# A fused graph-attention kernel: a band's sums leave PSUM through ScalarE, and the head's fused weights and bias are made in another order

## The chip, the cores and the metric

One Trainium2 chip, one core. The kernel is one program written with explicit semaphores: each engine (TensorE, VectorE, ScalarE, GpSimd, SyncE) has its own list of instructions in a fixed order, and waits stand in that list. The metric is the device time of one execution in microseconds (us).

## What is computed

`x` is 4096x256, `adj` a 4096x4096 matrix of 0 and 1. Two graph layers follow each other, each with a residual and a layer norm.

```
Wh = x @ W.T
sim = Wh @ Wh.T / (norms * norms.T + 1e-8)
alpha = softmax(where(adj > 0 or diagonal, sim, -inf), axis=1)
x1 = layernorm(x + alpha @ Wh)

agg = (adj @ x1) / max(deg, 1)
self_f, nb_f = x1 @ W_self + b_self, agg @ W_nb + b_nb
out = relu(concat(self_f, nb_f) @ W_comb + b_comb)
return layernorm(x1 + out)
```

## The kernel before

**The head (to about 92 us).** x comes in 8 groups of 512 rows; TensorE transposes and projects each (L439, L450), VectorE splits the normalised rows ("unit rows") into a high and a low fp16 half (`split_units`, L827 and L832), TensorE transposes these (`transpose_unit`, L463) and ScalarE copies them out of PSUM (`keep_unit`, L680). `W_self` and `W_nb` are multiplied into the two halves of `W_comb` once: TensorE makes the two fused weights M1 and M2 into PSUM banks 2 and 3 (L497) and the fused bias into bank 4 (L500); ScalarE copies the weights (L707, L708), VectorE adds the last bias (L900). Banks 2 and 3 are those of the second unit's scores, banks 4 to 7 those of the weighted sums, banks 6 and 7 also those of the transposed unit rows.

**The first layer (to 618 us).** It runs over 8 *bands* `s` of 512 rows (4 tiles of 128) of the result. A band has 4 *chunks* `c`, a chunk 4 *units* `k`, a unit 2 blocks of 128 columns of the 4096. Unit 0 has blocks 6 and 7, unit 3 blocks 0 and 1. Since the scores are symmetric, a block whose number is at least `s` is computed, and the others are read back: the exponentials of computed blocks are written to a tensor in DRAM (`kept_exps`, L321) and come back transposed (L310). So band 0 computes all units, band 7 only one block of unit 0, and its 7 others in a chunk come by transposing loads, 28 in the band.

For a computed unit TensorE makes the scores (`similarities`, L516, 6 matmuls of 512 columns a block), ScalarE takes the exponential in PSUM (L727) and its high half (cast, L736), VectorE subtracts for the low half (L943) and multiplies both by the mask (L967). For a block that was read back, VectorE only masks (L958). The mask is unpacked from words of bits (L861). Then TensorE makes the weighted sum (`attend`, L539, L541, L543: 24 matmuls) into `out_ps`, 4 tiles of 257 columns in banks 4 to 7; column 256 is the softmax's denominator. `attend` runs three units (LEAD = 3) behind the scores, so a band's last three weighted sums stand among the next band's first scores:

```
            def attend_behind(s, c, q):
                if q >= LEAD:
                    attend(s, c, q - LEAD)
                elif isinstance(c, int) and c == 0:
                    if s > 0:
                        attend(s - 1, NC - 1, q - LEAD + UNITS)
```

**The band's end.** The banks of `out_ps` are those of every band. `read_attention(s - 1)` stands in VectorE's list behind unit 1 of chunk 0 of band `s`: it waits until the last weighted sum of band `s - 1` is done (`attended`), takes the reciprocal of the denominators (L978), and for each tile divides and adds x into `mixed` (L984), with `attn_read` counted up a tile. The first weighted sum of band `s` waits on TensorE for `attn_read`, tile by tile. The moments (L991 to L1006) follow behind unit 2, the normalisation (L1012) behind unit 3; GpSimd takes the power in between.

**Traffic.** SyncE issues nearly all DMAs from one list: adjacency halves (L269, 64 of 1 MB, two buffers), transposing loads (L310), writes of `kept_exps`, and a transposing move of the packed mask words (L285). ScalarE turns each adjacency half into signs (`take_signs`, L690), two in a chunk up to band 6, in its list behind units 1 and 3; VectorE packs them (`pack_row`, L841 to L854). Before it overwrites a buffer of high halves, ScalarE's cast waits until the write to `kept_exps` from it has landed.

**The second layer (618 us to the end)** multiplies the masks with x1 (L584) and applies M1 and M2 (L609). While band 7 runs, ScalarE and VectorE split the normalised rows of earlier bands for it (L749, L1046); the first of these waits for band 6's normalisation.

## Time and profile before

| | |
|---|---|
| median of 3 runs | 897.44 us (897.37 to 898.01) |
| the profiled execution | 895.18 us, of which the span from first to last instruction is 893.2 |
| TensorE matmul busy | 848.8 us, 95% of the span |
| VectorE busy | 615.3 us, 69% |
| ScalarE busy | 341.9 us, 38% |
| mean granted clock of TensorE | 0.993 of full speed |
| DMA | 147.10 MB |

A wait is idle time of an engine in front of an instruction, put down to the instruction that released it. Matmuls overlap, so a busy TensorE still has room in it: a matmul of 257 columns is shown with 0.27 us and the next starts 0.11 later. The end of band `s - 1` is where the first weighted sum of band `s` would start, so it is read from that matmul's start and the idle time before it.

### The profile page before, as it was taken

The page shows a single profiled execution, that of the slowest core. Times are in us where ns is not written, and L with a number is a line of the kernel's source. Part 1 is how long each engine was busy: PE and PEld are TensorE (multiplying, and loading weights), DVE is VectorE, ACT ScalarE, POOL GpSimd, SP SyncE. Part 2 cuts the span into 40 slices and gives each one's busy share as a digit, 9 for nine tenths or more (in the row PEclk, how much of TensorE's full clock was granted, in tenths as well). Part 3 has the DMA queues.
Part 4 walks back from the last instruction along what each step waited for, and adds up shares of the span by engine and source line. Part 5 has one row for each costly group of instructions (what it writes and reads, how often), then busy time and mean ns, then how long its engine had stood idle before and what let it go on. Part 6 is the DMA issues. An engine that isn't in the chain of part 4 may idle for free.

```text
span 893.2 us, 14608 instructions
## 1 busy us (share of the span) xinstructions
PE 848.8 (95%) x5702; PEld 566.0 (63%) x5702; DVE 615.3 (69%) x1638; ACT 341.9 (38%) x400; POOL 29.0 (3%) x43
## 2 busy tenths in 40 slices
PE   6887999999999999989999999899999999999995
PEld 5774666666666767767777868687455455555553
DVE  2878867776697687777888788897465465464554
ACT  3998767556555546445454533121100000000000
POOL 1110000000000000000000000000000000000000
PEclk9999999999999999999999999999999999999998
DMA  7862999876788799989999999990211011011000
GB/s 261 265 208 86 277 336 298 237 211 186 212 210 230 189 232 244 234 225 230 258 256 270 240 237 205 175 186 4 39 34 45 27 25 48 24 34 38 24 25 23
DMA packets 229012, 147.10 MB, mean 165 GB/s; under 512 B 149712, under 2 KB 220752, under 8 KB 220752
## 3 DMA queue, kind: packets, MB, share of 16 engines
q1 hardware_dynamic: 226880, 144.74, 63.2%
q10 hardware_dynamic: 2064, 1.44, 0.5%
q8 instruction: 44, 0.72, 0.3%
q14 instruction: 24, 0.20, 0.1%
HBM read 76.94 MB, written 33.55 MB: 124 GB/s over the span
## 4 chain that ended last, share of the span: by engine, by line
issue 89%; DVE 4%; PE 3%; ACT 2%; DMA 1%; POOL 1%; SPq 0%; POOLq 0%; DVEq 0%; ACTq 0%
PE ps L450 1%; DVE values L912 1%; ACT square_junk L672 1%; ACT edges L690 1%; ACT similar L680 1%; DVE mask L832 1%; PE ps L439 1%; DMA Ph<-in_L_gnn_W_dram 1%; DVE exps_split L943 1%; DMA exps_split<-in_x_dram 0%; PE ps L497 0%; DVE mask L827 0%; DVE Ph L967 0%; DVE Pl L967 0%; PE ps L463 0%
## 5 line engine op out<-in xcount | busy, mean ns | idle before, releaser
L539 PE MATMUL ps<-values,Ph 128*128 128x257 f16 x1024 | 280.6, 274 | 10.9 <-DVE mixed L984 10.9
L541 PE MATMUL ps<-values,Ph 128*128 128x256 f16 x1024 | 281.4, 275 | 0.0
L543 PE MATMUL ps<-values,Pl 128*128 128x257 f16 x1024 | 279.8, 273 | 0.0
L584 PE MATMUL ps<-mask,values 128*128 128x512 f16 x1024 | 223.6, 379 | 0.4 <-DVE mask L861 0.4
L516 PE MATMUL ps<-similar 128*128 128x512 f16 x864 | 199.4, 379 | 6.5 <-DVE exps_split L943 4.5
L584 PEld LDWEIGHTS ps<-mask,values 128*128 128x128 f16 x1024 | 100.1, 98 | 118.2 <-DVE mask L861 0.9
L861 DVE TENSOR_SCALAR mask<-words 128x512 uint16<-128x512 uint16 x512 | 126.7, 288 | 53.7 <-PE ps L584 53.1
L727 ACT ACTIVATE ps<-ps,exp_bias 128x1024 f32<-128x1024 f32 (+1 forms) x80 | 80.2, 1002 | 198.8 <-PE ps L516 198.7
L943 DVE TENSOR_TENSOR exps_split<-ps,exps_split 128x1024 f16<-128x1024 f32 (+1 forms) x80 | 89.2, 1115 | 87.8 <-ACT exps_split L736 87.4
L516 PEld LDWEIGHTS ps<-similar 128*128 128x128 f16 x864 | 83.8, 98 | 93.6 <-DVE exps_split L943 6.2
L690 ACT ACTIVATE edges<-adj_in,minus_half 128x2048 uint8<-128x2048 int32 x64 | 128.6, 2009 | 25.0 <-DMA adj_in<-in_adj_dram 25.0
L539 PEld LDWEIGHTS ps<-values,Ph 128*128 128x128 f16 x1024 | 99.2, 97 | 37.3 <-issue 9.2
L541 PEld LDWEIGHTS ps<-values,Ph 128*128 128x128 f16 x1024 | 99.6, 97 | 21.6
L543 PEld LDWEIGHTS ps<-values,Pl 128*128 128x128 f16 x1024 | 101.3, 99 | 13.5
L792 ACT ACTIVATE similar<-ps 128x512 f16<-128x512 f32 x8 | 4.8, 597 | 244.8 <-PE ps L584 244.8
L736 ACT CAST exps_split<-ps 128x1024 f16<-128x1024 f32 (+1 forms) x80 | 74.2, 927 | 13.5 <-DMA kept_exps<-exps_split 10.7
L967 DVE TENSOR_TENSOR Ph<-exps_split,mask 128x1024 f16<-128x1024 f16 (+1 forms) x80 | 51.0, 638 | 8.4
L958 DVE TENSOR_TENSOR Ph<-mirror_in,mask 128x512 f16<-128x512 f16 x112 | 47.2, 421 | 12.0 <-DMA mirror_in<-kept_exps 9.2
L967 DVE TENSOR_TENSOR Pl<-exps_split,mask 128x1024 f16<-128x1024 f16 (+1 forms) x80 | 50.5, 631 | 0.0
L958 DVE TENSOR_TENSOR Pl<-mirror_in,mask 128x512 f16<-128x512 f16 x112 | 46.9, 418 | 0.0
L609 PE MATMUL ps<-adj_in,similar 128*128 128x256 f16 x384 | 44.5, 273 | 1.5 <-DVE similar L1138 1.5
L609 PEld LDWEIGHTS ps<-adj_in,similar 128*128 128x128 f16 x384 | 37.5, 98 | 9.2 <-issue 1.7
(106 smaller groups left out, 471.1 us busy)
## 6 DMA issues: line engine op xcount, KB each, us to landing
adj_in<-in_adj_dram SPq DMA_DIRECT2D x64, 1024.0 KB, 6.2
kept_exps<-exps_split SPq DMA_DIRECT2D x112, 256.0 KB, 3.1
X<-in_x_dram SPq DMA_DIRECT2D x4, 1024.0 KB, 9.0
out_dram<-similar SPq DMA_DIRECT2D x8, 512.0 KB, 2.9
exps_split<-in_x_dram SPq DMA_DIRECT2D x4, 512.0 KB, 4.5
mirror_in<-in_x_dram SPq DMA_DIRECT2D x4, 512.0 KB, 6.7
mirror_in<-kept_exps SPq DMA_TRANSPOSE x112, 4.3
similar<-values SPq DMA_TRANSPOSE x64, 2.4
```

The lines of the kernel that those rows point to most:

```text
L516: last = nc.tensor.matmul(sim_ps[k % 2][:, kk * SW:(kk + 1) * SW], similar[:, hj, d, ds(jb * P, P)], similar[:, hi, d, s * SW:(s + 1) * SW ...
L539: nc.tensor.matmul(out_ps[:, t, 0:D + 1], hi, row[:, 0:D + 1], start=first and kk == 0, stop=False, skip_group_check=True)
L541: nc.tensor.matmul(out_ps[:, t, 0:D], hi, row[:, LOW:LOW + D], start=False, stop=False, skip_group_check=True)
L543: last = nc.tensor.matmul(out_ps[:, t, 0:D + 1], lo, row[:, 0:D + 1], start=False, stop=end and kk == 1, skip_group_check=True)
L584: last = nc.tensor.matmul(ps[:, k, :], x1s[:, ds(jb, 1), at:at + P].rearrange("p o n -> p (o n)"), mask16[:, b, :], start=first and b == 0 ...
L609: last = nc.tensor.matmul(out, operand[:, ho, k, t * P:(t + 1) * P], Ms[:, m, hm, k, :], start=(i == 0), stop=(i == len(terms) - 1))
L690: nc.scalar.activation(edges[:, tile % 2, r * HALF:(r + 1) * HALF], adj_in[:, r, :], ACT.Sign, bias=minus_half[:, 0:1], accum_out=degree[: ...
L727: nc.scalar.activation(z, z, ACT.Exp, bias=exp_bias[:], scale=1.0 / SIM_SCALE ** 2).then_inc(exps, 1)
L861: return nc.vector.tensor_scalar(dst, w, abs(14 - n), 0x4000, ALU.logical_shift_left if n <= 14 else ALU.logical_shift_right, ALU.bitwise_and)
L943: nc.vector.tensor_tensor(out=split[:, :, 1, :], in0=z, in1=split[:, :, 0, :], op=ALU.subtract).then_inc(lows, 1)
L958: last = nc.vector.tensor_tensor(out=dst[:, k, kk, :], in0=mirror_in[:, k, kk, h, :], in1=mask16[:, 2 * pair_of(k) + kk, :], op=ALU.mult)
L967: last = nc.vector.tensor_tensor(out=dst[:, k, kks[0]:2, :].rearrange("p k (t n) -> p (k t) n", n=P), in0=split[:, :, h, :], in1=m, op=ALU ...
```

## The change

- **The head.** TensorE makes M1, transposes the last unit rows, makes M2, and starts the scores; the bias is summed behind the second unit's scores. ScalarE copies M1, the unit rows, M2. VectorE adds the last bias behind the masks of the first unit; the first weighted sum waits for it (`bias_done`), as bank 4 is its own.
- **The band's end.** The last weighted sum of a band and the first of the next go tile by tile (both blocks of tile 0, then of tile 1, ...), where each went through all four tiles for one block and then for the other. A finished tile is told of (`tile_summed`). In bands 1 to 7, behind unit 2 of chunk 0, ScalarE copies each of the last band's four tiles into a new tensor `sums` in SBUF, with `attn_read` counted up a copy. VectorE reads `sums` instead of PSUM, behind unit 3; the moments follow behind unit 0 of chunk 1, the normalisation behind unit 1. The last band's sums are still read from PSUM by VectorE.

```diff
-            pe.wait_ge(bc_done, 1)
-            for i, wT in enumerate((wselfT, wnbT)):
...
-            last.then_inc(fused, 1)
-
+            def fuse_weights(i, wT):
...
+            pe.wait_ge(wc_in, 16 * 6)
+            fuse_weights(0, wselfT)
             transpose_unit(NS - 1)
+            fuse_weights(1, wnbT)
...
+                in_turn = [(kk, t) for kk in range(2) for t in range(SUB)]
+                by_row = [(kk, t) for t in range(SUB) for kk in range(2)]
+                for kk, t in by_row if first or end else in_turn:
...
+                    if end and kk == 1 and t < SUB - 1:
+                        last.then_inc(tile_summed, 1)
                 last.then_inc(attended, 1)
...
                         similarities(s, c, q)
+                        if s == 0 and c == 0 and q == 1:
+                            sum_bias()
+                        if s == 0 and c == 0 and q == LEAD:
+
+                            pe.wait_ge(bias_done, 1)
                         attend_behind(s, c, q)
...
             act.wait_ge(fused, 1)
-            nc.scalar.copy(M1[:, :, :], ps[:, 2, :].rearrange("p (k d) -> p k d", k=KD))
+            nc.scalar.copy(M1[:, :, :], ps[:, 2, :].rearrange("p (k d) -> p k d", k=KD)).then_inc(fused_copied, 1)
+            keep_unit(NS - 1)
+            act.wait_ge(fused, 2)
             nc.scalar.copy(M2[:, :, :], ps[:, 3, :].rearrange("p (k d) -> p k d", k=KD)).then_inc(fused_copied, 1)
-            keep_unit(NS - 1)
...
+            def copy_sums(s):
+
+                since(act, mixed_done, SUB * s)
+                for t in range(SUB):
+                    if t < SUB - 1:
+                        act.wait_ge(tile_summed, (SUB - 1) * s + t + 1)
+                    else:
+                        act.wait_ge(attended, UPS * (s + 1))
+                    nc.scalar.copy(sums[:, t, :], out_ps[:, t, 0:D + 1]).then_inc(attn_read, 1)
+
             def iteration(s, c):
                 for k in range(UNITS):
                     unit_exps(s, c, k)
+                    if s > 0 and c == 0 and k == LEAD - 1:
+                        copy_sums(s - 1)
...
-                dve.wait_ge(attended, UPS * (s + 1))
+                if s < NS - 1:
+                    dve.wait_ge(attn_read, SUB * (s + 1))
+                else:
+                    dve.wait_ge(attended, UPS * NS)
+                source = sums if s < NS - 1 else out_ps
...
                     unit_mask(s, c, k)
+                    if s == 0 and c == 0 and k == 0:
+                        dve.wait_ge(fused, 2)
+                        dve.wait_ge(bias_summed, 1)
+                        nc.vector.tensor_tensor(out=bias[:], in0=ps[:, 4, 0:D], in1=bcomb_in,
+                                                op=ALU.add).then_inc(bias_done, 1)
...
-                    if finish and s > 0 and k == LEAD - 2:
+                    if s > 0 and (c, k) == (0, UNITS - 1):
                         read_attention(s - 1)
-                    if finish and s > 0 and k == UNITS - 2:
-                        dve.wait_ge(attn_read, SUB * s)
+                    if s > 0 and (c, k) == (1, 0):
+                        dve.wait_ge(mixed_done, SUB * s)
                         moments_of(mixed_tile, s - 1)
-                    if finish and s > 0 and k == UNITS - 1:
+                    if s > 0 and (c, k) == (1, 1):
                         normalise(x_tile(s - 1), mixed_tile, s - 1)
```

TensorE's list in the head, before (`wselfT` and `wnbT` lie in the tensor Pl, `W_comb` in `mixed`, the unit rows in `mask`):

```order
L490 MATMUL ps<-diag_max,ones 128x128
L497 MATMUL ps<-mixed,Pl 128x256 x8
L500 MATMUL ps<-mixed,Pl 128x256 x4
L463 MATMUL ps<-ident,mask 128x128 x16
L516 MATMUL ps<-similar 128x512 x48
```

and now:

```order
L493 MATMUL ps<-diag_max,ones 128x128
L499 MATMUL ps<-mixed,Pl 128x256 x4
L466 MATMUL ps<-ident,mask 128x128 x16
L499 MATMUL ps<-mixed,Pl 128x256 x4
L526 MATMUL ps<-similar 128x512 x24
L507 MATMUL ps<-mixed,Pl 128x256 x4
L526 MATMUL ps<-similar 128x512 x24
```

The transposes moved ahead of the second weight, the bias behind two units of scores.

ScalarE's list at the end of band 2 (units 1 and 2 of band 3, chunk 0; `edges` is a sign), before:

```order
L690 ACTIVATE edges,degree<-adj_in,minus_half 128x2048 [waits adj_ready1]
L727 ACTIVATE ps<-ps,exp_bias 128x512 [waits sims]
L736 CAST exps_split<-ps 128x4x128 [waits kept_done6,kept_done7,masked,exps]
L690 ACTIVATE edges,degree<-adj_in,minus_half 128x2048 [waits rows_packed,adj_ready0]
L727 ACTIVATE ps<-ps,exp_bias 128x1024 [waits sims]
```

and now:

```order
L708 ACTIVATE edges,degree<-adj_in,minus_half 128x2048 [waits adj_ready1]
L746 ACTIVATE ps<-ps,exp_bias 128x512 [waits sims]
L755 CAST exps_split<-ps 128x4x128 [waits kept_done6,kept_done7,masked,exps]
L766 COPY sums<-ps 128x257 [waits tile_summed,mixed_done]
L766 COPY sums<-ps 128x257 [waits tile_summed] x2
L766 COPY sums<-ps 128x257 [waits attended]
L708 ACTIVATE edges,degree<-adj_in,minus_half 128x2048 [waits rows_packed,adj_ready0]
L746 ACTIVATE ps<-ps,exp_bias 128x1024 [waits sims]
```

The four copies stand behind the cast of unit 2, and the sign of unit 3 behind the copies.

VectorE's list at the end of band 4 (from the packing behind unit 1 of band 5, chunk 0, on), before:

```order
L854 SCALAR_TENSOR_TENSOR row_words<-edges 128x256
L978 RECIPROCAL rsum<-ps 128x4
L980 TENSOR_SCALAR rsum<-rsum,big 128x4
L984 SCALAR_TENSOR_TENSOR mixed<-ps,rsum,X 128x256 x4
L861 TENSOR_SCALAR mask<-words 128x512 x2
L958 TENSOR_TENSOR Ph<-mirror_in,mask 128x512
```

and now:

```order
L885 SCALAR_TENSOR_TENSOR row_words<-edges 128x256
L892 TENSOR_SCALAR mask<-words 128x512 x2
L985 TENSOR_TENSOR Ph<-mirror_in,mask 128x512
L985 TENSOR_TENSOR Pl<-mirror_in,mask 128x512
L985 TENSOR_TENSOR Ph<-mirror_in,mask 128x512
L985 TENSOR_TENSOR Pl<-mirror_in,mask 128x512
L892 TENSOR_SCALAR mask<-words 128x512 x2
L985 TENSOR_TENSOR Ph<-mirror_in,mask 128x512
L985 TENSOR_TENSOR Pl<-mirror_in,mask 128x512
L985 TENSOR_TENSOR Ph<-mirror_in,mask 128x512
L985 TENSOR_TENSOR Pl<-mirror_in,mask 128x512
L1009 RECIPROCAL rsum<-sums 128x4
```

The reading of the sums moved behind units 2 and 3, and has `sums` for its source.

## Rows read from the trace of the kernel before

**Rows 1.** Waits, whole span: engine, line, releaser: us, times, longest.

```profile
ACT edges L690 <- DMA adj_in<-in_adj_dram: 25.0, 8, 8.8
PE ps L539 <- DVE mixed L984: 10.9, 6, 3.3
```

**Rows 2.** Timeline of the head: start, us, engine, line, operation; idle before, releaser.

```profile
64.02 3.62 PE L497 MATMUL ps<-mixed,Pl 128*128 128x256 f32 x16
...
65.18 1.67 DVE L832 SCALAR_TENSOR_TENSOR mask<-X,rnorm,mask 128x256 f16<-128x256 f32 x4
...
69.21 1.06 PE L463 MATMUL ps<-ident,mask 128*128 128x128 f16 x16
...
69.41 0.42 DVE L900 TENSOR_TENSOR bias<-ps,Ph 128x256 f32<-128x256 f32 x1 [0.51 <-PE ps L500]
...
69.89 0.59 ACT L708 COPY M<-ps 128x512 f32<-128x512 f32 x1
70.36 1.89 ACT L680 COPY similar<-ps 128x2048 f16<-128x2048 f16 x1
72.12 3.25 ACT L713 ACTIVATE values<-X,big 128x1024 f16<-128x1024 f32 x3
...
72.31 5.35 PE L516 MATMUL ps<-similar 128*128 128x512 f16 x24 [2.04 <-ACT similar L680]
...
78.70 2.76 PE L516 MATMUL ps<-similar 128*128 128x512 f16 x12 [1.04 <-DVE exps_split L943]
...
84.03 2.76 PE L516 MATMUL ps<-similar 128*128 128x512 f16 x12 [2.57 <-DVE exps_split L943]
```

**Rows 3.** Groups by form, VectorE's low half for the second layer: busy, mean ns.

```profile
L1046 DVE SCALAR_TENSOR_TENSOR values<-X,values 128x1792 f16<-128x1792 f32 x4 | 8.1, 2023 | 0.5 <-ACT values L749 0.5
```

**Rows 4.** Timeline of TensorE, first matmul of bands 2, 3, 4 and 7.

```profile
248.93 0.27 PE L539 MATMUL ps<-values,Ph 128*128 128x257 f16 x1 [1.15 <-DVE mixed L984]
...
322.61 0.27 PE L539 MATMUL ps<-values,Ph 128*128 128x257 f16 x1 [1.17 <-DVE mixed L984]
...
392.27 0.27 PE L539 MATMUL ps<-values,Ph 128*128 128x257 f16 x1 [2.46 <-DVE mixed L984]
...
570.63 0.37 PE L539 MATMUL ps<-values,Ph 128*128 128x257 f16 x1 [3.25 <-DVE mixed L984]
```

**Rows 5.** Timeline of ScalarE at the ends into bands 3 and 4.

```profile
322.03 0.59 ACT L736 CAST exps_split<-ps 128x512 f16<-128x512 f32 x1 [2.43 <-DMA kept_exps<-exps_split]
322.52 2.00 ACT L690 ACTIVATE edges<-adj_in,minus_half 128x2048 uint8<-128x2048 int32 x1
...
388.60 1.99 ACT L690 ACTIVATE edges<-adj_in,minus_half 128x2048 uint8<-128x2048 int32 x1
```

**Rows 6.** Windows: us, busy by engine (PE, PEld, DVE, ACT, POOL), PEclk, DMA share, GB/s.

```profile
392.91:396.32 3.41, 3.41 (x18) 2.38 (x17) 3.38 (x11) 0.00 (x0) 0.00 (x0) 0.50 0.17 51
```

**Rows 7.** Windows by stretch: bands 4 to 6, and band 7.

```profile
391.00:443.00 52.00, 50.73 (x376) 37.20 (x377) 40.30 (x105) 24.55 (x24) 1.01 (x1) 0.97 0.92 230
443.00:542.00 99.00, 96.15 (x766) 73.61 (x763) 81.74 (x232) 44.48 (x47) 2.01 (x2) 1.00 1.13 255
...
570.00:618.00 48.00, 47.37 (x399) 39.52 (x400) 41.95 (x128) 8.84 (x9) 1.01 (x1) 0.96 0.72 130
```

**Rows 8.** Timeline of SyncE, the transposing loads of band 7.

```profile
562.50 39.23 SPq L310 DMA_TRANSPOSE mirror_in<-kept_exps  x28
```

**Rows 9.** The page's DMA issues: count, median us from issue to landing.

```profile
mirror_in<-kept_exps SPq DMA_TRANSPOSE x112, 4.3
```

**Rows 10.** Timeline of VectorE at the end into band 7.

```profile
569.53 0.17 DVE L978 RECIPROCAL rsum<-ps 128x4 f32<-128x4 f32 x1
...
571.58 0.48 DVE L861 TENSOR_SCALAR mask<-words 128x512 uint16<-128x512 uint16 x2
...
573.45 1.40 DVE L991 BATCH_NORM_STATS2 stats<-mixed 128x6 f32<-128x256 f32 x4
...
578.83 0.49 DVE L861 TENSOR_SCALAR mask<-words 128x512 uint16<-128x512 uint16 x2
...
581.44 0.49 DVE L861 TENSOR_SCALAR mask<-words 128x512 uint16<-128x512 uint16 x2
```

More of the change, by code:

```diff
@@ L82, in gnn_kernel @@
         mixed = sb("mixed", [P, SUB, D], f32)
+        sums = sb("sums", [P, SUB, D + 1], f32)
         minus_half = sb("minus_half", [P, SUB], f32)
@@ L490, in _, with sum_bias @@
             nc.tensor.matmul(ps[:, 5, 0:P], ones32[:], diag_max[:], start=True, stop=True).then_inc(max_spread, 1)
[L492 to L494 removed]
+            def fuse_weights(i, wT):
                 for kd in range(KD):
                     for km in range(KD):
[L497 to L502 removed]
+                        last = nc.tensor.matmul(ps[:, 2 + i, kd * D:(kd + 1) * D], wT[:, km, kd * P:(kd + 1) * P],
+                                                wcomb_in[:, KD * i + km, :], start=(km == 0), stop=(km == KD - 1))
+                last.then_inc(fused, 1)
+            def sum_bias():
+                pe.wait_ge(bc_done, 1)
+                for k in range(2 * KD):
+                    last = nc.tensor.matmul(ps[:, 4, 0:D], bcast[:, k, :], wcomb_in[:, k, :],
+                                            start=(k == 0), stop=(k == 2 * KD - 1))
+                last.then_inc(bias_summed, 1)
+            pe.wait_ge(wc_in, 16 * 6)
+            fuse_weights(0, wselfT)
             transpose_unit(NS - 1)
+            fuse_weights(1, wnbT)
             def similarities(s, c, k):
@@ L898, in _ @@
             pack_row(SUB - 1)
-            dve.wait_ge(fused, 1)
-            nc.vector.tensor_tensor(out=bias[:], in0=ps[:, 4, 0:D], in1=bcomb_in, op=ALU.add).then_inc(
-                fused_copied, 1)
             dve.wait_ge(scale_done, 1)
```

49 lines of the change are left out of this document (21 added, 28 removed).

## The prediction

> **What bounds the kernel now.** I read the page first, then the waits of the whole span, then the timeline of the two places that the change touches, and the clock and the DMA shares last. On the page TensorE is the busiest engine by far, so an edit is worth what it does to TensorE's idle time, unless it slows another engine so much that TensorE waits anew. In the waits the largest idle sum of TensorE inside the program stands in front of the first weighted sum of a band, 10.9 us in 6 waits, released by VectorE's reading of the last band's sums [rows 1]. From about 96 us to the end of band 7 at 618 us TensorE's matmuls show no other wait of more than 0.3 us, so time taken out of these six comes out of the end, provided that masks, exponentials and transfers can come sooner too. Whether they can is the open question: the same table has ScalarE waiting 25.0 us for adjacency blocks [rows 1].
>
> The profiled execution took 895.18 us (span 893.2 and 2.0 around it); the median of the three runs is 897.44. I make the sum in the profiled execution and take it off the median. About 0.2%, 1.8 us, is what a measurement of this kernel can tell from no change.
>
> **Part 1, the head.** Before, TensorE makes both fused weights and the bias, and only at 69.21 transposes the last unit rows, which were ready at 66.85 (65.18 + 1.67); ScalarE's copy of them runs from 70.36 to 72.25, and the first scores start behind it at 72.31 [rows 2]. The 16 instructions of the fused weights take 3.62, so one weight, or the bias, takes 1.8. Now: the first weight from 64.02 to 65.8, transposes from 66.9 to 68.0 (1.06), ScalarE's copy from 68.05 to 69.95 (1.89), meanwhile the second weight until 69.8 and then its copy, 0.59, until about 70.45 (the next instruction on ScalarE starts some 0.1 before the end). The first scores come at 70.0 in place of 72.31, but ScalarE's high values at 70.45 in place of 72.12, and this 1.67 is what counts: the first exponential stands behind them on ScalarE. The bias sum, 1.8, now lies behind the second scores, from 75.3 (70.0 + 5.35 - 0.1) to 77.1. There TensorE would wait for VectorE's low halves until 77.03 (78.70 - 1.67 [rows 2]), so it costs nothing; without that cover it costs 1.8. The bias add, 0.42, moves into VectorE's chain between the first masks and the next low values, and that chain releases the fourth scores, for which TensorE waits 2.57 [rows 2]. Net **1.25 us earlier** (1.67 - 0.42), with bounds 0 and 2.3.
>
> **Part 2, the band ends.** Seven times ScalarE now makes four copies of 128x257 out of PSUM. No such row exists. A copy of 512 columns takes 0.59, the copy of 2048 takes 1.89 [rows 2]: 0.85 ns a column and 0.16 us fixed, so 0.38 us for 257; the bounds are 0.22 (nothing fixed) and 0.59. From the end of ScalarE's copy at 72.25 to TensorE's scores at 72.31 it takes 0.06 [rows 2]. The weighted sum that ends a band now goes tile by tile, so three copies run under it, and the fourth tile is wanted only 18 matmuls into the next sum. TensorE's wait is thus (ScalarE free + 0.38 + 0.06 - end of the band), or none; the end of a band is TensorE's start less its wait [rows 4].
>
> - Into band 1 TensorE has no wait, and gets none.
> - Into band 2 (1.15): the unit's scores end one weighted sum (2.6) before the band does; exponential and cast of 1024 columns take two times 1.03 by the rate above, so ScalarE is free 0.5 before the end. Some 0.1 stays: **gain 1.05**.
> - Into band 3 (1.17, end 321.44): ScalarE's cast waits 2.43 for an earlier write to DRAM, and ScalarE is free at 322.52, where its next instruction started [rows 5]. Copy and handover give 322.96; TensorE started at 322.61. **Loss 0.35.**
> - Into band 4 (2.46, end 389.81): ScalarE was free at 388.60, where it began the sign that now stands behind the copies [rows 5]. The wait goes. Behind it the granted clock was 0.50, the 1.2 GHz level, for 3.41 us [rows 6], which cost half of that, 1.7. It goes too: **gain 4.16**.
> - Into bands 5 and 6 (10.9 less the four others, 2.87 together): ScalarE has fewer exponentials to make, so these waits go at this place.
> - Into band 7 (3.25): ScalarE has nothing to do. A second dip follows this wait: the clock averages 0.96 over the 48 us of band 7 [rows 7], which is 1.9 lost. **5.1 freed.**
>
> The 28 copies, 10.6 us, lie in ScalarE's idle time. VectorE's read, moments and normalisation come up to a chunk later, with the same work.
>
> **Part 3, what is late next.** From 391 to 443 us the DMA share is 0.92, from 443 to 542 it is 1.13 [rows 7], so in bands 5 and 6 the transfers are at their limit, and ScalarE waits for adjacency. What TensorE has gained by band 4 (1.25 + 1.05 - 0.35 + 4.16 = 6.1) I let the transfers follow, since they still have 8% of 52 us, 4.2, to spare until 443. What is freed into bands 5 and 6 I count at **0**: TensorE comes to band 6's masks sooner, the transfers do not, and the wait moves there. Bounds 0 and 2.87.
>
> In band 7 the 28 transposing loads take 39.23 us to issue from 562.50 on, 1.40 each [rows 8], and land 4.3 later by the median [rows 9]. The seventh, which completes unit 3, lands at 562.5 + 8.4 + 4.3 = 575.2. VectorE filled this time with the read (569.53 to 571.58, 2.05), the moments and the normalisation (573.45 to 578.83, less a unit's 1.87: 3.5) [rows 10]. Now it waits, has unit 3 masked at 576.0, reads for 2.05 and masks the next unit for 2.6 (578.83 to 581.44 [rows 10]): 580.65. TensorE is free from 567.4 (570.63 - 3.25); the 16 weighted sums take 47.4 less 1.9 of clock and 18 score matmuls of 0.22 [rows 2, 7], 2.6 each; four of them and scores of 1.3 bring it to 579.1: 1.5 are waited again. In the chunk after that VectorE has 2.6 + 3 times 1.87 + 3.5 and a low half of the second layer, 2.0 [rows 3], 13.7 in all, against TensorE's 11.7: 2.0 more. **Net gain 1.6** of 5.1, bounds 0 and 5.1.
>
> Sum: 6.1 + 0 + 1.6 = 7.7 us. That makes 887.5 of the profiled 895.18, and 897.44 - 7.7 = **889.7 us** as a median.
>
> On the transfers the Trainium skill speaks otherwise. Its page "DMA: Bandwidth & Descriptors", section "Where 436 GB/s comes from", says that for transfers between HBM and SBUF a limit of about 358 GB/s binds. The stretch from 443 to 542 us moved 255 GB/s [rows 7], so by that rule the transfers have room there, the two waits into bands 5 and 6 stay gone, and the time is the first rival's. The share of 1.13 in the same row speaks against it; I go by the share, and the rule keeps a chance.
>
> **Rivals.**
> - *The transfers keep up.* All that is freed stays: 6.1 + 2.87 and 1.6 to 5.1, that is 10.6 to 14.1, 886.8 to 883.3 us. For: before the band end into 7 TensorE never waits for a mask, so there is some reserve. Against: the share of 1.13. This is what the Trainium skill's limit would give. Chance 0.19.
> - *The transfers take band 4's gain too.* They cannot follow by 4.16; the head, bands 2 and 3 and band 7 remain: 1.25 + 1.05 - 0.35 + 1.6 = 3.55, 893.9 us. For: the share is already 0.92 before 443. Chance 0.19.
> - *Slower: ScalarE stands behind a transfer when the band ends.* In ScalarE's order the copies come behind a cast that waits for a DRAM write and a sign that waits for adjacency. If at the ends into bands 3 to 6 the transfer is as late as at band 3, each costs 2.43 + 0.44 = 2.9, and 1.7 of clock as behind the wait of 2.46: 18.4, against 1.17 + 4.16 + 2.87 = 8.2 before, less 1.25 + 1.05 + 1.6 elsewhere: 6.3 slower, 903.7 us. It decides from where ScalarE gets free less than 0.44 before the end. For: the 25.0 us of adjacency waits. Against: into band 4 ScalarE was free 1.2 us before the end [rows 4, 5]. Chance 0.05.
> - *The change does not do what it says.* Each wait only changes its releaser, from VectorE's read to ScalarE's copy, at the old length; about 1 us at the head is left, 896.4 us. Chance 0.05.
>
> **How the numbers follow.** The forecast has the remaining 0.52; 889.7 is its value. Faster by over 0.2%: 0.52 + 0.19 + 0.16 (of the second rival's 0.19) = 0.87; within 0.2%: 0.03 + 0.05 = 0.08; slower 0.05. The range goes from 885.0, inside the first rival, to 895.0, beyond the second; outside lie part of the first, the third and the fourth, some 0.17.
>
> **What would show it.** Right: TensorE no longer waits for the read of the sums into bands 2, 4, 5, 6 and 7, and waits some 1.5 into band 3, released by ScalarE's copy; first scores near 70.0 and ScalarE's high values near 70.45; no stretch at clock 0.50 near 392; new waits of TensorE for masks, about 3 us in band 6 and 3.5 in band 7, behind transposing loads or VectorE's moved steps. Wrong: no waits in band 6 (first rival), waits for masks already in band 4 or 5 (second), waits of over 2.4 us for ScalarE's copies (third).

## The result, and the profile after

| | before | after |
|---|---|---|
| median | 897.73 us (4 runs, 897.37 to 899.33) | 884.62 us (4 runs, 883.81 to 885.66) |
| ratio | | 0.985 (0.9834 to 0.9866) |
| the profiled execution | 895.18 us, span 893.2 | 883.81 us, span 881.9 |
| the same pair once more (e5) | 896.44 us (8 runs) | 886.30 us (4 runs), ratio 0.9885 (0.9857 to 0.9914) |

The ratios, here and below, leave out runs that took over 1.5% more than the fastest of their kernel; only e11 has such runs, two.

The change takes 13.1 us off in the first comparison and 10.1 in the other. The forecast was 889.7, a gain of 7.7, with a range that ends at 885.0; the first comparison lies 0.4 under that end. Between the two profiled executions stand 11.4 us, not 13.1: the profiled execution of the kernel before was 2.55 under its median, that of the kernel after 0.8 under its own. This difference turns out to belong to the explanation. And 1.8 of the 11.4 lie ahead of the first place that the change touches: TensorE's matmul on `diag_max` starts at 63.73 before and at 61.92 after, behind the same instructions. In the profiles below it starts anywhere from 61.92 to 65.19.

**Waits after, whole span** (engine, line, releaser: us, times, longest):

```profile
ACT edges L708 <- DMA adj_in<-in_adj_dram: 25.7, 8, 7.2
...
ACT exps_split L755 <- DMA kept_exps<-exps_split: 14.0, 9, 2.5
DVE Ph L985 <- DMA mirror_in<-kept_exps: 12.7, 9, 4.4
...
ACT sums L766 <- PE ps L554: 5.5, 12, 2.6
```

and the group of the first matmuls of a tile, with its idle time by releaser, and the group of the copies (busy, mean ns of one, idle before):

```profile
L550 PE MATMUL ps<-values,Ph 128*128 128x257 f16 x1024 | 279.1, 273 | 5.5 <-DVE Pl L994 3.2 <-DVE Pl L985 1.4 <-ACT sums L766 0.9
...
L766 ACT COPY sums<-ps 128x257 f32<-128x257 f32 x28 | 9.5, 386 | 5.5 <-PE ps L554 5.5
```

Where 10.9 us stood behind VectorE's read of the sums [rows 1], 0.9 stand behind ScalarE's copies, and 4.6 have come up behind masks (L994, L985). ScalarE now waits for TensorE's sums (5.5) more than TensorE for ScalarE's copies. A copy of 128x257 took 386 ns; the forecast had 0.38 us. In this profile the one place where a copy is waited for is the end into band 3, as forecast, behind the cast that waits for a DRAM write. ScalarE there:

```profile
317.09 0.59 ACT L755 CAST exps_split<-ps 128x512 f16<-128x512 f32 x1 [1.76 <-DMA kept_exps<-exps_split]
317.57 1.22 ACT L766 COPY sums<-ps 128x257 f32<-128x257 f32 x4
```

and TensorE:

```profile
318.10 0.27 PE L550 MATMUL ps<-values,Ph 128*128 128x257 f16 x1 [0.92 <-ACT sums L766]
```

**Head after**, timeline (start, us, engine, line, operation; idle before, releaser), to be read beside [rows 2]:

```profile
61.92 0.46 PE L493 MATMUL ps<-diag_max,ones 128*128 128x128 f32 x2 [1.88 <-ACT X L693]
...
62.22 2.79 PE L499 MATMUL ps<-mixed,Pl 128*128 128x256 f32 x8
...
65.11 1.70 PE L466 MATMUL ps<-ident,mask 128*128 128x128 f16 x16
...
66.64 1.95 PE L499 MATMUL ps<-mixed,Pl 128*128 128x256 f32 x8
...
66.85 1.87 ACT L698 COPY similar<-ps 128x2048 f16<-128x2048 f16 x1 [1.22 <-PE ps L466]
...
68.77 5.35 PE L526 MATMUL ps<-similar 128*128 128x512 f16 x24 [0.18 <-ACT similar L698]
69.11 3.23 ACT L732 ACTIVATE values<-X,big 128x1024 f16<-128x1024 f32 x3
...
73.96 1.89 PE L507 MATMUL ps<-mixed,Pl 128*128 128x256 f32 x8
...
76.94 0.42 DVE L1062 TENSOR_TENSOR bias<-ps,Ph 128x256 f32<-128x256 f32 x1
...
81.34 2.76 PE L526 MATMUL ps<-similar 128*128 128x512 f16 x12 [2.90 <-DVE exps_split L970]
```

The wait of 2.04 in front of the first scores has become 0.18, the bias sum (1.89) costs nothing, the bias add took the 0.42 of before, and the fourth scores wait 2.90 in place of 2.57. Counted from the matmul on `diag_max`, the first weighted sum comes at 22.02 (83.94 - 61.92) in place of 22.90 (86.63 - 63.73). That is a gain of 0.88, and it contains a stretch of low clock that the profile of before did not have here: the first row of the next view. Its other rows are bands 4 to 6, and band 7 (windows: us, busy of PE, PEld, DVE, ACT, POOL, PEclk, DMA share, GB/s; the share is the time of all packets over that of 16 engines, so it can pass 1):

```profile
63.06:66.47 3.41, 3.31 (x19) 2.38 (x18) 3.31 (x10) 1.07 (x2) 1.14 (x2) 0.50 0.18 70
...
391.00:443.00 52.00, 52.00 (x400) 38.59 (x398) 42.46 (x107) 27.40 (x28) 1.01 (x1) 1.00 0.99 253
443.00:532.00 89.00, 86.46 (x698) 67.37 (x696) 74.63 (x214) 44.05 (x51) 2.02 (x2) 1.00 1.12 258
558.00:607.00 49.00, 46.91 (x405) 38.76 (x404) 44.03 (x136) 9.11 (x10) 1.01 (x1) 1.00 0.85 138
```

Near 392 and 570, where before ran at 0.50, the clock stays at 1.00. The DMA share before 443 rose from 0.92 to 0.99, the transfers did follow there, and behind 443 it is 1.12, where TensorE waits for band 6's masks. Its waits for masks, two in band 6 and three in band 7:

```profile
518.43 0.28 PE L550 MATMUL ps<-values,Ph 128*128 128x257 f16 x1 [1.49 <-DVE Pl L994]
527.54 0.28 PE L550 MATMUL ps<-values,Ph 128*128 128x257 f16 x1 [1.05 <-DVE Pl L985]
...
570.88 0.28 PE L550 MATMUL ps<-values,Ph 128*128 128x257 f16 x1 [0.80 <-DVE Pl L994]
578.14 0.28 PE L550 MATMUL ps<-values,Ph 128*128 128x257 f16 x1 [0.35 <-DVE Pl L985]
584.56 0.28 PE L550 MATMUL ps<-values,Ph 128*128 128x257 f16 x1 [0.94 <-DVE Pl L994]
```

They are 2.54 and 2.09 us. The expectations of e4 and e8 name them with other times and somewhat longer; the text goes by these rows.

### The profile page after: what moved, and what is told of

It reads as the page before. It is cut to its first block, busy times and chain, and to the rows that moved or that the text cites. A ratio compares the mean times of both kernels' runs of the same rounds, so it can differ in the third digit from the quotient of the medians.

```text
span 881.9 us, 14642 instructions
## 1 busy us (share of the span) xinstructions
PE 844.9 (96%) x5702; PEld 564.7 (64%) x5702; DVE 615.2 (70%) x1638; ACT 351.1 (40%) x428; POOL 29.1 (3%) x43
## 2 busy tenths in 40 slices
DMA packets 229012, 147.10 MB, mean 167 GB/s; under 512 B 149712, under 2 KB 220752, under 8 KB 220752
## 4 chain that ended last, share of the span: by engine, by line
issue 89%; DVE 4%; ACT 4%; PE 2%; DMA 1%; POOL 1%; SPq 0%; POOLq 0%; DVEq 0%; ACTq 0%
ACT edges L708 1%; ACT similar L698 1%; DVE values L939 1%; ACT square_junk L690 1%; PE ps L453 1%; DVE exps_split L970 1%; DMA exps_split<-in_x_dram 1%; DMA Ph<-in_L_gnn_W_dram 0%; DVE mask L863 0%; PE ps L442 0%; DVE Pl L994 0%; DVE mask L858 0%; DVE Ph L994 0%; POOL rstd L417 0%; POOL rnorm L400 0%
## 5 line engine op out<-in xcount | busy, mean ns | idle before, releaser
L985 DVE TENSOR_TENSOR Ph<-mirror_in,mask 128x512 f16<-128x512 f16 x112 | 47.2, 422 | 14.9 <-DMA mirror_in<-kept_exps 12.7
L994 DVE TENSOR_TENSOR Ph<-exps_split,mask 128x1024 f16<-128x1024 f16 (+1 forms) x80 | 51.0, 638 | 8.8 <-DVE exps_split L970 0.5
L994 DVE TENSOR_TENSOR Pl<-exps_split,mask 128x1024 f16<-128x1024 f16 (+1 forms) x80 | 50.6, 632 | 0.0
L985 DVE TENSOR_TENSOR Pl<-mirror_in,mask 128x512 f16<-128x512 f16 x112 | 46.9, 419 | 0.0
```

The costliest lines, as they stand in the source:

```text
L985: last = nc.vector.tensor_tensor(out=dst[:, k, kk, :], in0=mirror_in[:, k, kk, h, :], in1=mask16[:, 2 * pair_of(k) + kk, :], op=ALU.mult)
L994: last = nc.vector.tensor_tensor(out=dst[:, k, kks[0]:2, :].rearrange("p k (t n) -> p (k t) n", n=P), in0=split[:, :, h, :], in1=m, op=ALU ...
```

## The experiments

First theory after the result (e1 to e4): the forecast's steps make 9.5 of the 11.4 us between the two profiles, the head 0.9 of them, and the rest is how executions of one kernel differ. Rivals: the head is worth more, or the band ends took 2 us more in typical executions. From e5 on the theory is that the head is worth more in most executions than in the one that was profiled. All runs of the table below are read at the same three marks of TensorE: the matmul on `diag_max` (**start**), the first weighted sum (the **head** is the time between the two), and the first matmul of the second layer (the **middle**, from the first weighted sum to there). From the last mark to the end every profile shows 274.9 us, so start + head + middle + 274.9 is the span.

| profile of | start | head | middle | stretches of 3.41 at 0.50 in head / middle |
|---|---|---|---|---|
| before | 63.73 | 22.90 | 531.73 | 0 / 2 |
| before, e1 | 63.65 | 27.56 | 525.60 | 3 / 0 |
| before, e12 | 64.07 | 25.95 | 528.16 | 2 / 1 |
| ends only, e3 (old head) | 65.01 | 27.01 | 521.76 | 3 / 0 |
| before, filled, e6 | 62.17 | 22.90 | 527.92 | 0 / 1 |
| head only, e2 | 65.19 | 23.06 | 528.62 | 1 / 1 |
| after | 61.92 | 22.02 | 523.05 | 1 / 0 |
| after, e5 | 63.70 | 21.88 | 523.39 | 1 / 1 |
| read early, e4 | 64.13 | 21.89 | 522.80 | 1 / 1 |
| after, filled, e7 | 63.92 | 21.37 | 522.70 | 0 / 1 |
| late adjacency halved, e8 | 62.71 | 23.15 | 515.87 | 2 / 0 |
| early adjacency, e9 | 63.53 | 21.89 | 516.93 | 1 / 0 |
| early and filled, e10 | 63.50 | 21.37 | 516.25 | 0 / 0 |
| adjacency from ScalarE, e11 | 64.19 | 22.98 | 526.36 | 1 / 1 |

(Two stretches may follow each other without a gap, as in e1 below; the low stretch at the very end of every program is left out.)

**e1, the kernel before once more.**

> The kernel before, unchanged, run and profiled once more. Of the 13.1 us that the change gained, 11.4 stand between the two profiled executions, and there the profiled execution of the kernel before was 2.3 us under its median. Theory: the forecast's own steps account for 9.5 us, and the rest is how executions of one kernel differ: start-up (the matmul on diag_max ran at 63.73 before and 61.92 after the change) and stretches of low clock. Then this profile, if it is near 897.4, shows the further 2 us as a later start-up or another stretch at 0.50, with the same waits at the same band ends as in the first profile. Rival: a typical execution of the kernel before loses the 2.3 us in waits at band ends or for masks, which the change removes; then the band ends into bands 4 to 7 show over 12 us of waits and lost clock, where the first profile showed 8.6 of waits and about 3.6 of clock. Time: 897.4, ratio 1.000 within 0.002.

896.93 us (10 runs), ratio 0.9993 (0.9971 to 1.0015). TensorE in the head of this execution:

```profile
63.65 0.77 PE L490 MATMUL ps<-diag_max,ones 128*128 128x128 f32 x2 [1.87 <-ACT X L675]
64.21 6.40 PE L497 MATMUL ps<-mixed,Pl 128*128 128x256 f32 x16
...
75.27 5.35 PE L516 MATMUL ps<-similar 128*128 128x512 f16 x24 [2.04 <-ACT similar L680]
81.67 2.76 PE L516 MATMUL ps<-similar 128*128 128x512 f16 x12 [1.05 <-DVE exps_split L943]
87.00 4.38 PE L516 MATMUL ps<-similar 128*128 128x512 f16 x12 [2.56 <-DVE exps_split L943]
91.21 0.27 PE L539 MATMUL ps<-values,Ph 128*128 128x257 f16 x1
```

and windows of it:

```profile
63.65:91.21 27.56, 21.91 (x90) 12.80 (x91) 19.94 (x36) 20.37 (x20) 1.69 (x3) 0.83 0.26 79
63.00:69.83 6.83, 6.18 (x16) 5.05 (x17) 5.12 (x15) 2.27 (x2) 2.34 (x3) 0.50 0.32 131
86.89:90.31 3.42, 3.31 (x8) 1.19 (x9) 3.32 (x5) 3.39 (x4) 0.00 (x0) 0.50 0.76 189
```

The waits are those of the first profile [rows 2]: 2.04, 1.05 and 2.56. What is longer is the work at 0.50: the fused weights 6.40 in place of 3.62, the fourth scores 4.38 in place of 2.76. Both low stretches begin inside waits: at 63.00 in the 1.87 in front of the matmul on `diag_max`, and at 86.89 in the 2.56 in front of the fourth scores. The head is 4.7 longer than in the profile that the forecast used, with the same program. The rival expected over 12 us of waits and lost clock into bands 4 to 7; here there is no low clock in the middle at all, so it falls for this execution. Of the band ends five wait as in the first profile, to 0.02, but the one into band 7, where the first profile shows 3.25 [rows 4], waits 1.42:

```profile
570.50 0.27 PE L539 MATMUL ps<-values,Ph 128*128 128x257 f16 x1 [1.42 <-DVE mixed L984]
```

So the theory's "same waits" hold at five ends of six, and the first profile lost less in the head than this one, and more behind it. The mean clocks are 0.993 in the first profile, 0.991 in this one, and 0.989 as the median of the 19 timed runs of before that stood beside e1 to e4. They do not explain all: this execution has the lower clock of the two profiled ones and the shorter span (891.7 against 893.2).

**e2, the head alone.** Edit: the first part of the diff and its ScalarE and VectorE counterparts, nothing at the band ends.

> The kernel before with the head's edit alone: M1, transposes, M2, the bias behind the second scores. Theory (the forecast's Part 1, as measured after the change): the first weighted sum comes 0.9 us earlier, counted from the matmul on diag_max, and all of it reaches the end: -0.9, 896.5 us, with bounds -1.3 and 0. Rival A: the head is worth 2.3 or more, and is the step that was undersized: 895.1 or less. Rival B: what the head gains is lost at the waits into bands 2 and 3 or at the masks: 897.4.

893.05 us against 897.99, ratio 0.9946 (0.9924 to 0.9967): 4.9 less, between 3.0 and 6.8. Rival A holds, the theory's 0.9 falls. The median clock rose from 0.989 to 0.992. In its profile the first scores come 6.21 behind the matmul on `diag_max`, and one low stretch remains, in the fourth scores.

**e3, the ends alone.** Edit: the change without the head's part.

> The change without the head's edit: only the four copies of a band's sums, the tile order of a band's last and first weighted sums, and VectorE's later read. Theory: it takes off what the traces show of the band ends, 1.4 + 0.1 + 4.3 + 0.6 + 2.1 = 8.5 us, and the 2 us by which typical executions of the kernel before are longer than the profiled one if these belong to the band ends: 886.5 to 889 us. Rival A: the parts do not add, and without the head's gain the transfers are less late, so the ends alone give nearly the whole 13.1: 884.5 to 885.5. Rival B: 7 or less (890.4 or more), so that the head is worth 5.

889.12 us, ratio 0.9908 (0.9877 to 0.994): by the ratio 8.3 less, between 5.4 and 11.0; the medians lie 8.9 apart. The profile shows the old head at 27.01 with three low stretches. The theory's 8.5 lies in the interval; its time (up to 889.0) is passed by 0.1. Rival A falls. Rival B (7 or less) lies in part inside the interval, and its head of 5 is what e2 measured. With e2 the parts make 4.9 + 8.3 = 13.2, against 13.1 and 10.1 for the whole change; the intervals are too wide to show that they add closer than that.

**e4, VectorE's read one unit earlier.**

```diff
-                    if s > 0 and (c, k) == (0, UNITS - 1):
+                    if s > 0 and (c, k) == (0, UNITS - 2):
                         read_attention(s - 1)
-                    if s > 0 and (c, k) == (1, 0):
+                    if s > 0 and (c, k) == (0, UNITS - 1):
...
-                    if s > 0 and (c, k) == (1, 1):
+                    if s > 0 and (c, k) == (1, 0):
```

> The changed kernel, with VectorE's read of the sums behind unit 2 of chunk 0 in place of unit 3, the moments behind unit 3, the normalisation behind unit 0 of chunk 1; ScalarE's copies stay. Theory: of the 2.6 us that TensorE now waits for masks in band 7 (0.96 at 569.8, 0.51 at 577.5, 1.10 at 583.4), the last two stand behind the read and the moments that moved later, so they go (1.6), the first stays: 883.0 us against 884.6. Rival A: these waits are the transposing loads' and stay, so no change, 884.6. Rival B: the read now stands in front of unit 3's masks before the copies are done, in every band, and costs up to 0.5 a band: 886 to 888.

885.32 us, ratio 0.986 (0.9825 to 0.9895), not to be told from the change. In its waits:

```profile
PE ps L550 <- DVE Pl L994: 3.5, 3, 2.0
...
PE ps L550 <- DVE Pl L985: 0.7, 1, 0.7
```

The waits for masks changed places (4.2 in 4, where after had 4.6 in 5) and stayed; those in band 7 went from 0.80, 0.35 and 0.94 to 0.72 and 2.01. The theory falls: with VectorE's steps earlier the waits come earlier, and their sum in band 7 does not fall. That these steps have no part in them is not shown.

**e5, the change once more.**

> The changed kernel, unchanged, run and profiled once more, beside the kernel before on the same chip. Theory: the head is the step that was undersized. From the matmul on diag_max to the first weighted sum the kernel before took 22.9 in the profile that the forecast was made from, where no stretch at 0.50 fell into the head, but 27.6 in the second profile of the same kernel and 27.0 with its old head in the run of the ends alone, where 10.24 us at 0.50 did; the new head took 22.0, 23.1 and 21.9, with 3.41 us at 0.50 each time. Then here again 21.5 to 23.5, and a mean clock of 0.993 to 0.995 against 0.989 before. Rival: the stretches fall anywhere by chance, and the new head too shows 26 or more in some executions. Time: 884.6, within 1.

886.30 us (885.27 to 887.58), 10.1 under the 896.44 of before in the same comparison, and higher than the expected 884.6 by 1.7. The head took 21.88. Its waits for masks are 4.3 in three, and this time a copy is waited for into band 6 (0.66) and not into band 3. In the seven profiles of the new head without added matmuls it takes 21.88 to 23.15 with one or two low stretches; the old head took 22.90, 25.95, 27.01 and 27.56. That the new head would not show 26 is so in these seven; the rival falls.

**e6, the old head, filled.**

```diff
+            def fill(out, n):
+                for i in range(n):
+                    nc.tensor.matmul(out, ident16[:], similar[:, 0, 0, 0:out.shape[-1]], start=True, stop=True)
...
+            pe.wait_ge(ut_copied, 1)
+            fill(ps[:, 0, :], 6)
             pe.wait_ge(max_laid, 1)
...
+                    fill(ps[:, 0, :], 7)
                     pe.wait_ge(ut_copied, NS)
...
+                        if s == 0 and c == 0 and q in (2, 3):
+                            fill(ps[:, 5, P:512], 4 if q == 2 else 10)
                         similarities(s, c, q)
```

> The kernel before, with 27 matmuls added that compute nothing that is used, put where TensorE waits in the head: 6 in front of the matmul on diag_max (wait 1.87), 7 in front of the first scores (2.04), 4 in front of the third (1.05), 10 in front of the fourth (2.57). Theory: the old head's loss is low clock behind these waits; with TensorE at work through them the stretches at 0.50 in the head go or get fewer, the head takes 22.9 to 24, and the mean clock rises from 0.989 to 0.992 or more: 893 to 895.5 against 897.6. Rival A: the stretches do not hang on these waits: 10 us at 0.50 stay in the head, and the added matmuls, which take twice as long there, make it 897 to 899. Rival B: the head gets shorter, but bands 5 to 7 give it back, as the transfers set the time there: 896.5 to 897.6 with a mean clock of 0.992.

891.25 us against 896.44, ratio 0.9945 (0.9924 to 0.9966): 4.9 less, between 3.0 and 6.8, more than expected, with nothing of the change in it. The median clock rose from 0.991 to 0.995. TensorE in its head:

```profile
60.14 1.46 PE L469 MATMUL ps<-similar,ident 128*128 128x512 f16 x6
62.17 0.46 PE L496 MATMUL ps<-diag_max,ones 128*128 128x128 f32 x2 [0.57 <-ACT X L684]
62.46 3.62 PE L503 MATMUL ps<-mixed,Pl 128*128 128x256 f32 x16
...
68.54 1.67 PE L469 MATMUL ps<-similar,ident 128*128 128x512 f16 x7
70.75 5.35 PE L522 MATMUL ps<-similar 128*128 128x512 f16 x24 [0.53 <-ACT similar L689]
...
82.47 2.76 PE L522 MATMUL ps<-similar 128*128 128x512 f16 x12 [0.94 <-DVE exps_split L952]
85.07 0.27 PE L545 MATMUL ps<-values,Ph 128*128 128x257 f16 x1
```

and the window of it:

```profile
62.17:85.07 22.90, 21.04 (x112) 12.17 (x112) 18.33 (x33) 18.75 (x19) 1.70 (x3) 1.00 0.26 83
```

The fused weights take 3.62 and the fourth scores 2.76 again, and the head 22.90 (85.07 - 62.17), to the hundredth that of the first profile. So the added matmuls cost nothing and save nothing of the work, and the clock is at 1.00 through it. By itself that profile could be chance, as the first profile of before shows the same head without them. But the three profiles with added matmuls (e6, e7, e10) have no low stretch in the head, where ten of the eleven others have one to three, and the times say the same. Both rivals fall.

**e7, the new head, filled** (6 in front of the matmul on `diag_max`, 12 in front of the fourth scores).

> The changed kernel with 18 such matmuls: 6 in front of the matmul on diag_max (wait 1.88), 12 in front of the fourth scores (2.90). Theory: the one stretch of 3.41 at 0.50 that the new head shows goes, which is worth the 0.5 to 0.65 by which its first scores come later than without one (6.85 and 6.72 behind the matmul on diag_max, against 6.21): 883.5 to 884.3. Rival: it stays, 884.6, or the matmuls delay the M1 work by up to 0.5: 885.1.

884.15 us (882.25 to 889.83), ratio 0.9871 (0.9818 to 0.9924), against 886.30 for the change on the same chip: the times alone do not tell them apart. The profile does: 21.37 for the head in place of 21.88, no low stretch in it, median clock 0.996 against 0.9935. TensorE waits here in front of the transposes:

```profile
67.10 1.07 PE L466 MATMUL ps<-ident,mask 128*128 128x128 f16 x16 [1.00 <-DVE mask L871]
```

In the profile of after this wait is not there: the first weight, at 0.50, fills it. So one stretch at 0.50 on the first weight costs the new head 0.5 us and not 1.7.

**e8, late adjacency halved.**

```diff
+                width = HALF // 2 if tile >= 24 else HALF
-                sp.dma_start(adj_in[:, r, :],
-                             adj[ds(tile * P, P), r * HALF:(r + 1) * HALF]).then_inc(adj_ready[r], 16)
+                sp.dma_start(adj_in[:, r, 0:width],
+                             adj[ds(tile * P, P), r * HALF:r * HALF + width]).then_inc(adj_ready[r], 16)
```

> The changed kernel, with only the first half of the columns of each adjacency load from tile 24 on (0.5 MB in place of 1 MB each, 16 loads); what stands in the other half of the buffer is an earlier tile's, so the masks of those rows are in part another tile's. Theory (the forecast's Part 3): the waits of TensorE for masks in band 6 (1.65 and 1.21) stand behind adjacency blocks and transposing loads that the transfers deliver late; with less to move they go: 2.5 to 3 less, 881.6 to 882.1 against 884.6. Rival A: the waits in band 6 come from VectorE's moved read or its packing: 884 to 885. Rival B: with the band 6 waits gone, TensorE waits as much more in band 7 for the transposing loads, which hang on band 6's end: 883.5 to 884.5.

What the run leaves out is half the columns of the late adjacency, so its output is not that of the kernel; its lists of instructions are those of the change, with 16 shorter loads. 880.28 us (878.39 to 883.40), ratio 0.9827 (0.9793 to 0.9862): 6.0 under the change on the same chip, twice what was expected, though its head fell on two low stretches. Its waits, and its window of bands 5 and 6:

```profile
DVE Ph L986 <- DMA mirror_in<-kept_exps: 4.0, 6, 1.8
...
ACT edges L709 <- DMA adj_in<-in_adj_dram: 3.9, 2, 3.2
```

```profile
443.00:532.00 89.00, 89.00 (x724) 70.07 (x722) 78.98 (x226) 46.18 (x54) 2.01 (x2) 1.00 1.00 205
```

TensorE is busy for all of the 89 us, and there is no wait for a mask left in band 6 nor in band 7, although VectorE's order is that of the change. Both rivals fall, and with them a part of the forecast: the waits of band 7 go with the late transfers, with VectorE's sum of work unchanged.

**e9, the same loads earlier.**

```diff
-    return min(PROLOGUE + (n + min(AHEAD, AHEAD * n // UPS)) // 2, 2 * NT)
+    return min(PROLOGUE + (n + min(AHEAD, AHEAD * n // UPS)) * 9 // 16, 2 * NT)
```

> The changed kernel, with the adjacency halves due at 9/16 a unit in place of 1/2: the same 64 loads, signs and packings, the last of them some 13 units sooner, in band 5 in place of band 6. Theory: with half of the late adjacency left away the kernel took 880.3 and showed no wait for masks from band 4 on, so what the transfers take back is about 6 us, and it comes from how much there is to move between 440 and 532 us; spread over the bands before, which have DMA shares of 0.6 to 0.8, it is 3 to 5 less: 881.5 to 883.5 against 886.3 on that chip. Rival A: the earlier bands are as full, the waits move there: 885 to 888. Rival B: more signs and packings a band delay ScalarE's exponentials or VectorE's masks in bands 1 to 4: 887 or more.

879.54 us (878.64 to 881.88), ratio 0.9828 (0.9792 to 0.9864), about 2 under the expected range (1.1 of it may be the chip's: before took 895.32 beside this run and 896.44 beside e5); the middle took 516.93, as with half the late bytes.

```profile
443.00:532.00 89.00, 89.00 (x723) 70.09 (x722) 76.66 (x222) 36.21 (x44) 2.02 (x2) 1.00 0.99 222
```

No byte was saved; 36 GB/s of them moved out of the stretch (258 to 222), and the waits for masks went. Both rivals fall.

**e10, earlier loads and the filled head.**

> The earlier adjacency of the run before, with the 18 matmuls in the head's two waits. Theory: the two add: 1 to 2 less than the earlier adjacency alone, 880 to 882. Rival: an earlier start of the bands meets later transfers, so that they do not add: the same as the earlier adjacency alone.

878.46 us (877.78 to 880.90), ratio 0.9819 (0.9783 to 0.9854). The profile has no low stretch ahead of the last one, head 21.37, middle 516.25. This is the lowest time of all, 1.1 under e9, which the intervals do not separate from it; the head's 0.5 stands in the profiles.

**e11, adjacency from ScalarE's queue.**

```diff
-                    for tile, r in halves_packed(s, c, k):
-                        if tile < NT - 1:
-                            next_adj(tile, r)
...
                     for tile, r in halves_packed(s, c, k):
                         take_signs(tile, r)
+                        if tile < NT - 1:
+                            act.wait_ge(signed, half(tile, r))
+                            act.dma_start(adj_in[:, r, :], adj[ds((tile + 1) * P, P), r * HALF:(r + 1) * HALF]).then_inc(
+                                adj_ready[r], 16)
```

> The changed kernel, with the adjacency loads from band 0 on issued by ScalarE behind the sign that frees the buffer, in place of SyncE: the same bytes in the same bands, but a transposing load no longer stands behind an adjacency load in SyncE's list. Theory A (the DMA engines' share bounds bands 5 and 6): the waits for masks in band 6 stay within 1 us, 885 to 887. Theory B (the order in SyncE's list bounds them: a transposing load that stands behind an adjacency load is issued only as the block lands): the waits go, 881 to 883. ScalarE's own issues, some 0.05 to 1 us each and 56 of them, lie in its idle time.

892.9 us as the median of eight runs (888.79 to 899.80; the two left out took 926), ratio 0.9977 (0.9942 to 1.0011): neither theory's time, and about that of the kernel before. Its waits:

```profile
ACT exps_split L752 <- DMA kept_exps<-exps_split: 40.8, 16, 8.2
...
PE ps L547 <- DVE Pl L986: 4.4, 2, 3.4
...
PE ps L547 <- ACT sums L763: 2.7, 1, 2.7
...
PE ps L547 <- DVE Pl L995: 1.9, 2, 1.2
```

The waits for masks are still there, 6.3 us, so neither theory has it. But the writes to `kept_exps` came later too, so the run does not settle whether the share of the DMA engines or the order in SyncE's list makes the masks late. And the third rival of the forecast shows itself: ScalarE's casts wait 40.8 for writes to `kept_exps`, where after has 14.0, and one band end stands 2.7 behind ScalarE's copies. What makes the writes later when the adjacency loads leave SyncE's list was not tried.

**e12, the kernel before a third time.**

> The kernel before, unchanged, for a third profile of it. Theory: the head, from the matmul on diag_max to the first weighted sum, takes 25 to 28, with 6 us or more at 0.50 in it, as in two of the three profiles with the old head so far; and the time from there to the second layer 525 to 532. Rival: 22.9 with no low clock, as in the profile that the forecast was made from. Time 896 to 898.

896.39 us (8 runs). The head took 25.95 with two low stretches, the middle 528.16 with one: the theory holds. The wait into band 7 is once more not the 3.25 of the first profile:

```profile
571.87 0.27 PE L539 MATMUL ps<-values,Ph 128*128 128x257 f16 x1 [1.32 <-DVE mixed L984]
```

## Why the forecast was off, step by step

- **Part 1, the head: the term that was mis-sized.** Forecast 1.25, with 2.3 as the upper bound; timed alone 4.9 (e2). Its durations held: copy 1.87 (1.89), bias 1.89 hidden, bias add 0.42, the fourth scores late by 0.3. What failed is the sentence "I make the sum in the profiled execution and take it off the median". In that execution the head ran at 1.00 throughout; in the other three profiles with the old head as it was, two or three stretches at 0.50 lie there, and it takes 25.95 to 27.56 in place of 22.90. The new head shows one, at most two. The mean head is 25.9 over the four old ones and 22.4 over the seven new ones, 3.5 apart, and filling the old head's waits, without the change, gave the same 4.9 (e6). So the head's gain is for the larger part clock. At a clock of 1.00 in both, the old head takes 22.90 and the new one 21.37 (e6 against e7): 1.53, near the 1.25, so the price of the waits was right and the clock was missing. The Trainium skill states on its page "TensorE: Matmul & The Clock Gate", section "What's actually happening", that at a kernel's start the number of matmuls at the lower rate varies from run to run of the same kernel. The heads of 22.90, 25.95 and 27.56 of one program show such a spread some 64 us into it.
- **What stays open there.** The three profiles of before lie at spans of 893.2, 891.7 and 893.0, where the median of the timed runs beside e1 was 896.0. The mean clocks (0.993, 0.991 and 0.991 against 0.989) say that a median run has still more low clock; 0.002 of 896, as an estimate 1.8 us. Where in the program it lies, no profile shows. The middle takes 528.4 as the mean of the five profiles with old band ends (before, e1, e2, e6, e12) and 522.7 of five with new ones and the adjacency as it was (after, e3, e4, e5, e7); that is 5.7 apart, and with the head's 3.5 the profiles give 9.2 of the 10.1 to 13.1 that the times give. Which of the head's two edits takes more of the low clock's cost away, the earlier transposes or the later bias, was not tried apart.
- **Part 2, the band ends.** The waits went into bands 2, 4, 5, 6 and 7 and stayed into band 3 (0.92 behind a copy, some 1.5 forecast). Copies took 386 ns. Into band 2 the forecast's own terms leave nothing: ScalarE is free 0.5 before the end, and copy and handover take 0.44, so the 0.1 that it let stay was a slip; no wait is there. The low stretches near 392 and 570 went with the waits in this pair of profiles. They are one stretch of 3.41 each, so 1.7 lost at most; the 1.9 of band 7 came from the rounded 0.96. And they too differ between executions: the kernel before had two, none and one in its middle. All of it together was forecast at 6.46 (1.05 - 0.35 + 4.16 + 1.6), and e3 measured 8.3, between 5.4 and 11.0, which does not tell the two apart.
- **A second error of the same kind, the other way.** The wait of 3.25 into band 7 and the low clock behind it, which the forecast counted as 5.1 freed, differ between executions too: the five profiles with the old band ends show 3.25, 2.80 (e2), 1.42 (e1), 1.32 (e12) and 1.15 (e6), and low clock behind the first two alone. So the execution that the forecast was made from had the least to lose in the head and the most at this end. The two errors pull against each other, and that the sum came as near as it did is in part luck.
- **Part 3, bands 5 and 6.** Right in kind: the wait moved to band 6's masks (2.54 us, about 3 forecast). That the transfers follow until 443 was let pass by the forecast with 6.1 to make up and 4.2 to spare; they did. The whole change left 4.6 us of waits for masks, and e8 and e9 show whose they are: fewer bytes, or the same bytes earlier, and they are gone. The first rival (the transfers keep up) has the time nearest to the result and is wrong in its mechanism. The Trainium skill's page "DMA: Bandwidth & Descriptors", section "Where 436 GB/s comes from", gives about 358 GB/s as the limit that binds between HBM and SBUF. By it there was room; here TensorE waited at 258 GB/s and a DMA share of 1.12, and did not at 222 GB/s and 0.99. The measurement decides. Whether the waits come from the engines' share or from SyncE's order stays open (e11).
- **Part 3, band 7.** The size came near (TensorE's three waits in band 7 of after, 0.80, 0.35 and 0.94, make 2.1, where 3.5 were forecast), the reason did not hold: the forecast put them in good part on VectorE's moved read and moments. Moving them earlier moved the waits and took none away (e4), and halving the late adjacency took them away with VectorE's order as it was (e8).
- **The second rival** (the transfers take band 4's gain) did not happen: 52.00 us of TensorE work in the 52 us up to 443. **The third** did not in the change, at 1.76 us of one cast's wait into band 3 (and 0.66 behind the copies into band 6 in e5); e11 shows it at one end, 2.7, where ScalarE's casts wait 40.8 in sum in place of 14.0. **The fourth** is out: 10.9 us behind the read became 0.9 behind the copies.

## What to carry to other kernels

Before a sum from one profile is taken off a median, compare that execution's time and mean clock with the timed runs: an execution 2 us under the median may lack just the loss that the change removes. A second profile of the kernel before, unchanged, shows which waits and stretches belong to the kernel and which to that execution; here it would have corrected two terms. Where TensorE waits 2 us at a time, price the wait and the work behind it at either clock, and try some matmuls without a use in the wait; here they were worth as much as the head's edit. When freed time turns into a wait for transfers, spread the transfers before touching the engines: here due times that end the adjacency 12 units earlier took 6 us out of the middle.

## What the runs showed of the hardware beside this

- The same instructions in the same order took 22.90, 25.95 or 27.56 us from one execution to the next. In e1 nearly the whole difference stands where the granted clock was 0.50: 6.40 in place of 3.62 and 4.38 in place of 2.76, and 0.3 at the matmul on `diag_max`.
- 27 added matmuls in the old head's waits lengthened nothing (head 22.90 with and without them at the clock of 1.00).
- With 54 of the 64 adjacency loads issued from ScalarE's list in place of SyncE's, ScalarE's waits for writes to `kept_exps` came to 40.8 us in sum, where after has 14.0, with the same bytes moved (147.11 and 147.10 MB).
